# Attention on one core: the turn of an older tile stands ahead of the score in each step of TensorE

**Profile.** One profiled execution on the slowest core, in us unless ns is written; L12 is line 12 of the kernel. 1 busy time (PEld: TensorE's weight loads), 2 busy tenths in 40 slices (PEclk: granted clock), 3 DMA queues, 4 the chain that ended last, 5 costly groups with the idle time before them and its releaser, 6 DMA issues.

```text
span 631.4 us, 13733 instructions
## 1 busy us (share of the span) xinstructions
PE 613.5 (97%) x3755; PEld 478.1 (76%) x3755; DVE 449.8 (71%) x1295; ACT 404.7 (64%) x875; POOL 304.3 (48%) x362
## 2 busy tenths in 40 slices
PE   8999999999999999999999988999999999999997
PEld 6688997899878899788897766666666666666664
DVE  6766463555546456453343689999999999999995
ACT  6344232522546235453123589999999999999995
POOL 5331344022520134400223600688888888888885
PEclk9999999999999999999999998999999999999999
DMA  3010110310444012351107899988888888888822
GB/s 121 18 50 18 53 32 1 117 34 35 150 155 158 19 53 85 135 175 37 34 18 255 169 326 379 198 189 194 187 190 188 188 188 188 189 191 187 191 68 68
DMA packets 48805, 82.59 MB, mean 131 GB/s; under 512 B 5120, under 2 KB 13952, under 8 KB 48640
## 3 DMA queue, kind: packets, MB, share of 16 engines
q1 hardware_dynamic: 48336, 82.07, 48.9%
q10 hardware_dynamic: 432, 0.07, 0.1%
HBM read 52.76 MB, written 29.36 MB: 130 GB/s over the span
## 4 chain that ended last, share of the span: by engine, by line
PE 86%; issue 5%; ACT 4%; DVE 3%; DVEq 1%; DMA 1%; ACTq 0%
PE ps_s L1733 11%; PE ps_t L89 9%; PE ps_o L1839 8%; PE ps_v L108 6%; PE ps_v L110 6%; PE ps_v L109 6%; PE ps_u L108 5%; PE ps_u L110 5%; PE ps_u L109 5%; PE ps_z L1300 5%; PE ps_z L1305 4%; PE ps_z L1301 4%; PE ps_p L567 3%; ACT v L1697 2%; PE ps_k L89 1%
## 5 line engine op out<-in xcount | busy, mean ns | idle before, releaser
L1697 ACT ACTIVATE v<-v,low 128x512 f32<-128x512 f32 x256 | 178.3, 732 | 2.3 <-DVE low L1719 2.3
L1719 DVE CUSTOM_DVE_ANT_0 v<-ps_s,pL 128x512 f32<-128x512 f32 x256 | 166.2, 682 | 6.0 <-PE ps_s L1733 5.0
L89 PEld LDWEIGHTS ps_t<-ident,v_raw 128*128 128x128 f32 x1024 | 111.8, 141 | 30.2 <-DVE p_t L1747 8.5
L1733 PE MATMUL ps_s<-pL,pH 128*128 128x512 f32 x256 | 122.9, 481 | 4.4 <-DVE low L1719 1.1
L89 PE MATMUL ps_t<-ident,v_raw 128*128 128x128 f32 x1024 | 120.9, 242 | 4.1 <-DVE p_t L1747 1.6
L1646 POOL TENSOR_TENSOR fold<-v 128x512 f32<-128x512 f32 x60 | 77.4, 1291 | 57.8 <-ACT v L1697 55.7
L950 POOL TENSOR_TENSOR v_l<-v,v_h 128x512 fp32r<-128x512 f32 x16 | 20.8, 1297 | 154.7 <-ACT v_h L1089 154.7
L1747 DVE COPY p_t<-ps_t 128x512 f32<-128x512 f32 x120 | 82.4, 687 | 1.7 <-PE ps_t L89 1.7
L1682 ACT ACTIVATE p_t<-ps_t 128x512 f32<-128x512 f32 x136 | 81.4, 599 | 1.4 <-PE ps_t L89 1.3
L1733 PEld LDWEIGHTS ps_s<-pL,pH 128*128 128x128 f32 x256 | 47.9, 187 | 37.0 <-DVE low L1719 22.9
L1133 DVE TENSOR_TENSOR ut<-ps_u,ut 128x512 fp32r<-128x512 f32 x44 | 30.4, 690 | 51.4 <-ACT ut L982 51.4
(11 more groups left out here) (269 smaller groups left out, 1200.6 us busy)
## 6 DMA issues: line engine op xcount, KB each, us to landing
pH<-qk_dram SPq DMA_DIRECT2D x64, 256.0 KB, 6.9
pL<-qk_dram SPq DMA_DIRECT2D x64, 256.0 KB, 7.7
qk_dram<-qk SPq DMA_DIRECT2D x12, 512.0 KB, 3.4
x_ln<-in_x SPq DMA_DIRECT2D x16, 256.0 KB, 2.8
x_res<-in_x SPq DMA_DIRECT2D x16, 256.0 KB, 2.6
x_dram<-v SPq DMA_DIRECT2D x16, 256.0 KB, 3.1
v_sb<-v_dram SPq DMA_DIRECT2D x16, 256.0 KB, 9.3
x<-x_dram SPq DMA_DIRECT2D x16, 256.0 KB, 2.9
```

The lines of the kernel that those rows point to most:

```text
L89: return pe.transpose(out.bitcast(F32R), raw, ident[:, :])
L1697: act.activation(s_ring[:, n % RING, :], s_ring[:, n % RING, :], ACT.Exp, bias=low[:, n:n + 1], scale=-1.0, accum_out=total).then_inc(p_do ...
L1719: dve.tensor_tensor_reduce(s_ring[:, n % RING, :], ps_s[S_BANK[n]][:, :], mask[:, n // HEADS, :], -SCALE, 3.0e38, ALU.add, ALU.min, low[:, ...
L1733: pe.matmul(ps_s[S_BANK[n]][:, :], q_st[par][:, h, it * 128:(it + 1) * 128], k_st[par][:, h, :], start=True, stop=True).then_inc(s_mm, 1)
```

**Old kernel.**

| what | value |
|---|---|
| time, median of 3 runs | 634.69 us (633.23 to 635.31) |
| the profiled execution | 633.37 us, its span 631.4 us |
| PE, DVE, ACT, POOL busy over the span | 613.5, 449.8, 404.7, 304.3 us |
| exponential (L1697, ACT) | 256 of 732 ns |
| mask and maximum (L1719, DVE) | 256 of 682 ns |
| copy of a turned tile on DVE (L1747), on ACT (L1682) | 120 of 687 ns, 136 of 599 ns |
| score matmul (L1733) | 256 of 481 ns |
| 450 to 590 us: turn waited for a DVE copy | 18 times, 6.2 us, longest 0.4 |
| 450 to 590 us: score waited for the maximum | 37 times, 13.7 us, longest 0.8 |
| 450 to 590 us: maximum waited for the score | 5 times, 2.8 us, longest 0.6 |

**Reference program.**

```python
h = jnp.maximum(_layernorm(x, axis=-1), 0.0)
qkv = (h @ W).reshape(Bn, Nn, 3, H, HEAD_DIM).transpose(2, 0, 3, 1, 4)
q, k, v = qkv[0], qkv[1], qkv[2]
mask = jnp.where(adj == 0, -jnp.inf, 0.0)
scores = jnp.einsum('bhid,bhjd->bhij', q, k) / np.sqrt(HEAD_DIM) + mask
attn = jax.nn.softmax(scores, axis=-1)
out = jnp.einsum('bhij,bhjd->bhid', attn, v)
x = x + out.transpose(0, 2, 1, 3).reshape(Bn, Nn, OUT_DIM)
```

**Change tried.** In each step of attention TensorE issues the turn of the tile five back, or of the last batch's tile, and then the score; before it was the score and then the turn. The other engines' programs, the banks and the products are as before.

```diff
             for n in range(TILES):
-                if started(b, 1) or n >= EARLY_TILES:
-                    score(pe, n, b, par)
                 if n >= LAG:
                     transposes(n - LAG, b, par)
                 elif started(b, 1):
                     transposes(TILES + n - LAG, c, cp)
+                if started(b, 1) or n >= EARLY_TILES:
+                    score(pe, n, b, par)
                 for k in range(*PV_RANGE[n]) if started(b, 1) else ():
```

**Effect.** New time over old: 1.0278, so slower.

The changed kernel takes 651.41 us (median, 650.73 to 651.71) against 633.44 us (632.64 to 635.31) for the kernel before, six runs of each; the ratio is 1.0278 [1.0266, 1.0289]. That is 18.0 us more, as are the spans of the profiled executions (649.4 against 631.4 us). VectorE's last work on a batch (L1759) starts at 410.9 us for the first batch and at 610.5 us for the fourteenth before, at 412.5 and 628.1 us after: 13 batches take 199.6 and 215.6 us, or 1.23 us more for each.

A forecast was written before the change was run, and what follows sets the result against it. The prediction took attention to be bounded by nearly full VectorE and ScalarE, so new waits of VectorE would add time: 0.4 to 0.7 us in each of 15 batches, 6 to 10 us in all, giving 642 us (range 635 to 648).

The forecast's parts named there:

- little to win: Steady part of attention: VectorE busy 68.87 us of 70 and ScalarE 69.02, so at most about 1% to win.
- The wait at tile 10: Score of tile 10 now follows the turn of tile 5, held by VectorE's copy of tile 1; maximum waits about 0.4 us.
- The delay of the score of tile 15: Copy of tile 5 holds turn of tile 9, score of tile 14 and products; score of tile 15 comes 0.5 to 0.9 us later.
- the overlap of the two delays: Part of tile 15's delay falls into time already lost at tile 10, leaving 0.4 to 0.7 us more per batch.
- The way to the other side: Turn fits TensorE's wait for a score bank, products start 0.3 us earlier, tile 15's 0.56 us wait shrinks every second batch: about 632.5 us.
- The graph stage: The stage that ends before 380 us: nothing of the expected loss falls there.
- The wait of a turn for its exponential: Rival B in the experiments: this wait holds the scores; 647 us or more with old order in steps 10 and 14; no chance given.
- each score simply comes 0.3 us later in every step: Rival A in the experiments: delay behind its turn everywhere; 647 us or more with old order in steps 10 and 14; no chance given.

**Why the prediction had the direction right and the size wrong.**

The forecast was 642 us (635 to 648); the kernel takes 651.41, against 633.44 before.

**The cause.** In each step of attention TensorE now issues a turn (the four transposes of an older tile) ahead of the score, and the turn waits until VectorE has copied the tile four before it out of its bank. VectorE had next to no idle time to absorb a delay (68.87 of 70 us busy before), and at two places of each batch it now gets a score only behind a turn that its own copy has just released. It loses 1.22 us in a batch of 15.35 us. From the start of its copy of tile 1 to its maximum of tile 10 it now takes 1.81 us instead of 1.21, and from its copy of tile 5 to its maximum of tile 15 it takes 4.41 us instead of 3.79. Fifteen batches make 18.3 us; 18.0 were measured. With the new order in steps 10 and 14 alone the kernel took 646.29 us, 12.4 more than before. With the new order kept everywhere and VectorE's copies of tiles 1 and 5 one step earlier it took 640.71 us, 10.7 less than the changed kernel, though the same early copies made the old order 2.9 us slower: the new order costs 18.0 us with the copies where they were and 4.2 with the early ones. So the wait of a turn, and of the score behind it, for those two copies is the main cause.

**That there was little to win**, at most about 1%, was not put to a hard test. VectorE and ScalarE stood at 98% and 99% busy, and none of the seven other kernels was faster than the kernel before.

**The wait at tile 10**, said to be about 0.4 us, was right in place, and that the changed kernel loses 0.42 us there is luck: two errors cancel. The turn was counted with 0.29 us and the score with 0.5 us to its end; in the trace the score starts 0.37 us after the turn (499.17 to 499.54) and its maximum 0.69 us after the score (499.54 to 500.23). By itself the step costs 0.60 us, as the kernel with the new order in steps 10 and 14 alone shows. In the changed kernel 0.17 of these 0.60 are already lost at tile 9, which the prediction had not seen: the turn of tile 4 now stands between the products of step 8 and the score of tile 9 (498.13 and 498.50). This second delay adds nothing while the first is there, because VectorE's copy of tile 1 starts ahead of both maxima; it came to light where the first was gone, with 0.18 us when tiles 1 and 5 were copied earlier. The Trainium skill, page "Perfetto Trace Analysis", section "Tensor Engine Instruction (MATMUL, LD_WEIGHTS)", says that a matmul's end in the profile is an estimate and that the acknowledgement of the write to PSUM and the semaphore come after it; the trace agrees, where a score listed with 0.47 us is followed by its reader 0.69 us after its start.

**The delay of the score of tile 15**, said to be 0.5 to 0.9 us, was right: 0.62 us. Half of it is the turn of tile 10 itself, which now comes between the products and that score: with the new order in step 15 alone it is 0.33 us per batch (638.4 us). The other half is the score of tile 14: 0.29 us with the new order in steps 10 and 14 alone. The prediction put this half down to the copy of tile 5, which holds the turn of tile 9 and the products. It held them before as well: that turn started 0.78 us after the copy, and the products 0.43 us after the turn (493.06, 493.84, 494.27). What is new is that the score of tile 14 stands between this turn and the products, which now start 0.76 us after the turn (502.20, 502.96).

**The step that failed** is the overlap of the two delays: "Part of this falls into the time that VectorE has lost at tile 10 anyway", by which 0.4 us at tile 10 and 0.5 to 0.9 us at tile 15 became 0.4 to 0.7 us in all. Nothing of it falls there. The delay of tile 15 is counted from the copy of tile 5, and that copy is VectorE's own instruction behind the maximum of tile 10: time lost at tile 10 moves the copy too, and with it the turn, the products and the score of tile 15. In each kernel VectorE starts the maximum of tile 15 an almost fixed time after the copy, 3.79 us before and 4.41 after. With the new order in step 15 alone, where nothing is lost ahead of that copy, the time is 4.10 to 4.20 us; with the old order put back in steps 10 and 14, where 0.3 us are lost ahead of it, it is 4.10 to 4.19. So the losses add: 0.60 up to tile 10 and 0.62 at tile 15 are the 1.22 us of a batch. Without the discount the prediction's own terms give 0.9 to 1.3 us in 15 batches, 14 to 20 us in all, where 18.0 were measured. The term for tile 10 was short by 0.2 us besides.

**The way to the other side**, that the turn fits into TensorE's wait for a score bank and the products start 0.3 us earlier, did not come about. The products of step 14, which stand ahead of the score of tile 15, started 1.21 us after VectorE's copy of tile 5 before (493.06 and 494.27) and start 1.50 us after it now (501.46 and 502.96). The products of step 8 gain nothing either. They start 1.56 us ahead of the maximum of tile 8 before (488.47 and 490.03) and 1.55 us after (496.27 and 497.82):

```profile
494.93 0.53 PE L89 MATMUL ps_t<-ident,v_raw 128*128 128x128 f32 x4 [0.39 <-DVE p_t L1747]
...
495.30 0.46 PE L1733 MATMUL ps_s<-pL,pH 128*128 128x512 f32 x1
...
495.60 0.45 PE L89 MATMUL ps_t<-ident,v_raw 128*128 128x128 f32 x4
...
495.88 0.46 PE L1733 MATMUL ps_s<-pL,pH 128*128 128x512 f32 x1
...
496.27 1.92 PE L1839 MATMUL ps_o<-p_t,v_sb 128*32 128x512 f32 x16
```

This is the timeline of the changed kernel ahead of the products of step 8. The turn of tile 2 waits for VectorE's copy of tile 14, and behind it stand the score of tile 7, the turn of tile 3 and the score of tile 8. It waited for that copy in the kernel before too (its weight load by 0.42 us, at 487.14), a third copy right ahead of its turn beside those of tiles 1 and 5, which the prediction took for the only ones. The time in which TensorE had waited for a score bank is now filled by the score that the turn holds back. That moving this copy would free the products sooner is argued from these lines; it was not tried.

**The graph stage** was left alone, as said: VectorE is busy 184.36 us of the first 345 before and 184.53 after.

**Rivals.** The wait of a turn for its exponential is not what holds the scores: between 450 and 590 us of the changed kernel no turn is listed as waiting for one, and copying tiles 1 and 5 earlier, which moves no exponential forward, took 10.7 us off. That each score simply comes 0.3 us later in every step is excluded by the kernel with the old order in steps 9, 10, 14 and 15 (638.36 us): 12 changed steps cost 4.7 us, all of it at one tile. There the maximum of tile 11 starts 0.32 us late, because its score stands behind two turns, of which the first waits for the copy of tile 1.

**What to carry to other kernels.**

Where two engines feed each other through banks, put the instruction that the busiest engine needs next ahead of one that waits for that engine's own last output; the other way round the busiest engine waits for its own copy, then for the other engine's work and back, at each such place (0.60 us at tile 10 here). Count a delay from the last event of the busiest engine on which it depends. If that event comes after the place where an earlier delay has been paid, the two add up (tiles 10 and 15 here: the copy of tile 5 follows the maximum of tile 10); if it comes ahead of it, the longer delay hides the shorter (the 0.18 us of tile 9 within the 0.60 of tile 10). If a wait sits on a bank, moving the copy that frees it shows what it costs without touching the order of the waiting engine (10.7 us here), but try the same move on the other order as well, since here it cost 2.9 us there.

**What the runs showed of the hardware.**

A maximum that has waited for its score starts 0.68 to 0.70 us after the start of the score in the changed kernel (499.54 to 500.23, 505.18 to 505.87), although the score is listed with 0.46 to 0.47 us; where it is listed with 0.50 us, in the kernel before, it is 0.72 to 0.73 us (496.12 to 496.85). VectorE's next instruction can start 0.60 us after the start of a copy, but the turn that waits for this copy starts 0.74 to 0.75 us after it (498.42 to 499.17, 501.46 to 502.20). TensorE can use the bank about 0.14 us later than VectorE can go on. A turn that has waited, or that stands right behind the products, is also dearer in TensorE's stream: 0.37 and 0.36 us to the start of the score behind it (499.17 to 499.54, 504.82 to 505.18), where a turn in the middle of a full stream takes 0.29. The same idle time came back at the same tile in every batch; the Trainium skill, page "Perfetto Trace Analysis", section "Optimization Strategy", says that a gap that repeats on the engine that should be full can mean that there are too few buffers for the next tile. The trace agrees in that a bank held the chain at tile 10, but no bank had to be added: copying tiles 1 and 5 one step earlier took the 0.42 us at tile 10 away.
